# Router coefficients expert-major in the scratch, each expert's row loaded in one transfer per token group

**Profile.** One profiled execution on the slowest core, in us unless ns is written; L12 is line 12 of the kernel. 1 busy time (PEld: TensorE's weight loads), 2 busy tenths in 40 slices (PEclk: granted clock), 3 DMA queues, 4 the chain that ended last, 5 costly groups with the idle time before them and its releaser, 6 DMA issues. The chain is left out here.

```text
span 893.3 us, 11412 instructions; the slowest of 8 cores (887.4 to 893.3 us)
## 1 busy us (share of the span) xinstructions
PE 661.6 (74%) x3707; PEld 517.9 (58%) x3707; DVE 591.5 (66%) x1349; ACT 459.7 (51%) x1077; POOL 281.0 (31%) x388
## 2 busy tenths in 40 slices
PE   1967799996986529999999537629713698972887
PEld 1756699995765418777778314424203586751665
DVE  3688677874597316777777758865999434534576
ACT  1364666662374408888888245428601222322775
POOL 2284000001384001111110098746478711022430
PEclk9987999999695859999999856758955556995789
DMA  3630000000000123234442000001120311006021
GB/s 84 178 73 1 1 1 1 2 1 1 3 1 1 22 42 48 43 49 48 47 47 38 1 0 0 0 2 31 44 53 12 88 27 22 2 1 188 7 57 44
DMA packets 65066, 29.28 MB, mean 33 GB/s; under 512 B 27304, under 2 KB 62064, under 8 KB 65008
## 3 DMA queue, kind: packets, MB, share of 16 engines
q1 hardware_dynamic: 58608, 26.75, 15.9%
q10 hardware_dynamic: 6400, 1.81, 1.0%
HBM read 25.06 MB, written 3.49 MB: 32 GB/s over the span
## 5 line engine op out<-in xcount | busy, mean ns | idle before, releaser
L858 DVE TENSOR_TENSOR ffn_hl<-ffn_hf,ffn_hh 128x512 fp32r<-128x512 f32 x160 | 118.6, 774 | 51.2 <-ACT ffn_hh L949 49.4
L943 ACT ACTIVATE ffn_hf<-psum,b1T 128x512 f32<-128x512 f32 x160 | 108.6, 685 | 66.8 <-PE psum L75 65.6
L75 PE MATMUL psum<-ffn_xh,ffn_w1h 128*128 128x512 f32 x160 | 68.0, 425 | 37.8 <-DVE ffn_hl L858 37.8
L949 ACT ACTIVATE ffn_hh<-ffn_hf 128x512 fp32r<-128x512 f32 x160 | 95.6, 623 | 0.0
L75 PE MATMUL psum<-ffn_xl,ffn_w1h 128*128 128x512 f32 x160 | 65.9, 412 | 0.0
L75 PE MATMUL psum<-ffn_xh,ffn_w1l 128*128 128x512 f32 x160 | 65.5, 409 | 0.0
L75 PE MATMUL psum<-ffn_hh,ffn_w2h 128*128 128x512 f32 x160 | 65.2, 408 | 0.0
L75 PE MATMUL psum<-ffn_hh,ffn_w2l 128*128 128x512 f32 x160 | 64.2, 401 | 0.0
L75 PE MATMUL psum<-ffn_hl,ffn_w2h 128*128 128x512 f32 x160 | 63.9, 399 | 0.0
L903 POOL TENSOR_TENSOR ffn_w1l<-expert_w,ffn_w1h 128x512 fp32r<-128x512 f32 x8 | 10.3, 1294 | 163.2 <-ACT ffn_w2h L934 163.2
L594 DVE TENSOR_TENSOR attn_pTl<-psum,attn_pTh 128x512 fp32r<-128x512 f32 x64 | 42.3, 684 | 28.8 <-ACT attn_pTh L685 28.8
(11 more groups left out here) (362 smaller groups left out, 1831.2 us busy)
## 6 DMA issues: line engine op xcount, KB each, us to landing
ffn_coef_rows<-coef_scratch SPq DMA_DIRECT2D x8, 1024.0 KB, 29.0
expert_w<-in_L_ffn_w_dram SPq DMA_DIRECT2D x2, 1024.0 KB, 7.8
expert_w<-in_L_ffn_w_dram SPq DMA_DIRECT2D x8, 256.0 KB, 7.6
gd_expert_w<-in_L_ffn_w_dram SPq DMA_DIRECT2D x2, 1024.0 KB, 7.9
gd_expert_w<-in_L_ffn_w_dram SPq DMA_DIRECT2D x8, 256.0 KB, 7.4
ffn_coef_rows<-coef_scratch SPq DMA_DIRECT2D x8, 256.0 KB, 4.9
X<-in_x_dram SPq DMA_DIRECT2D x4, 256.0 KB, 7.1
L_blocks<-sc_Lt SPq DMA_DIRECT2D x32, 32.0 KB, 1.7
```

The lines of the kernel that those rows point to most:

```text
L75: ins = pe_nc.tensor.matmul(out, a, b, start=(start and n == 0), stop=(stop and n == 2), skip_group_check=skip)
L858: nc.vector.tensor_tensor(hl[:, n % 2, c, :], hf[:, c, :], hh[:, n % 2, c, :].bitcast(F32), ALU.subtract)\
L943: nc.scalar.activation(hf[:, c, :], psum[:, HB[c], :], ACT.Relu, bias=W.b1T[:, e * FC + c:e * FC + c + 1]).then_inc(hf_ready, 1)
L949: nc.scalar.activation(hh[:, n % 2, c, :], hf[:, c, :], ACT.Copy).then_inc(hh_ready, 1)
```

**Timings so far.**

- time, median of 3: 896.34 us (894.7 to 896.36)
- profiled execution: span: 893.3 us on the slowest core, 887.4 to 893.3 over the cores
- TensorE matmul busy: 661.6 us (74%)
- VectorE busy: 591.5 us (66%)
- ScalarE busy: 459.7 us (51%)
- GpSimd busy: 281.0 us (31%)
- main DMA queue: 58,608 packets, 26.75 MB, 15.9% of 16 engines' span

**Computes.**

```python
def _L1_ffn_ref(x, gate_w, gate_b, w1, b1, w2, b2):
    B, S, H, F, E, K = (4, 256, 128, 512, 8, 2)
    xf = x.reshape(-1, Hh)
    gate = jax.nn.softmax(xf @ gate_w + gate_b)
    topv, topi = jax.lax.top_k(gate, K)
    topv = topv / topv.sum(-1, keepdims=True)
    combine = (jax.nn.one_hot(topi, gate.shape[-1], dtype=xf.dtype) * topv[..., None]).sum(1)
    def body(acc, p):
        w1e, b1e, w2e, b2e, ce = p
        h = jax.nn.relu(xf @ w1e + b1e)
        y = h @ w2e + b2e
        return (acc + y * ce[:, None], None)
    out, _ = jax.lax.scan(body, jnp.zeros_like(xf), (w1, b1, w2, b2, combine.T))
    return out.reshape(Bb, Ss, Hh)
...
x = x + 0.5 * _L1_ffn_ref(_layernorm(x), ...)
x = x + _L1_attn_ref(_layernorm(x), ...)
x = x + 0.5 * _L1_ffn_ref(_layernorm(x), ...)
```

**Patch.** The router's coefficient tile is [partition, expert, tile] instead of [partition, tile, expert] in both expert stages of this kind, so after the transpose a scratch row is numbered expert first. The read of one expert's row becomes, in place of one broadcast transfer with its 512-byte pieces spread over the scratch, one broadcast transfer per group of 4 tiles, whose source is 2,048 contiguous bytes. Each such transfer has its own semaphore, and `combine` waits for that of its group. In ffn1 a row is then four transfers, in ffn2 one.

```diff
--- before.py
+++ after.py
@@ -182,7 +182,8 @@
         self.lg, self.ex = sb("logits", [P, T, E]), sb("exps", [P, T, E])
         self.one, self.two, self.tmp = (sb(n, [P, T, E]) for n in ("one", "two", "tmp"))
         self.top, self.tot, self.pick = (sb(n, [P, T]) for n in ("top", "total", "pick"))
-        self.coef = sb("coef", [P, T, E])
+        self.coef = sb("coef", [P, T, E] if biases else [P, E, T])
+        self.coef_flat = self.coef[:].rearrange("p a b -> p (a b)")
         self.coefT = sb("coefT", [T * E, P])
         if biases:
             self.bdiag = sb("bdiag", [T * E, T * D])
@@ -262,7 +263,8 @@
         chain.link(v.tensor_tensor(one[:], one[:], ex[:], ALU.mult))
         chain.link(v.tensor_reduce(self.tot[:], one[:], AX.X, ALU.add))
         chain.link(v.reciprocal(self.top[:], self.tot[:]))
-        v.scalar_tensor_tensor(self.coef[:], one[:], 0.5, self.each(self.top[:]), ALU.mult, ALU.mult)\
+        v.scalar_tensor_tensor(self.coef[:].rearrange("p e t -> p t e"), one[:], 0.5, self.each(self.top[:]),
+                               ALU.mult, ALU.mult)\
             .then_inc(self.coef_ready, 1)
         dve.wait_ge(self.coef_ready, 1)
 
@@ -337,8 +339,7 @@
 
         nc = self.nc
         pe.wait_ge(self.coef_ready, 1)
-        nc.tensor.transpose(self.psum[0:self.tiles * E, self.CT, 0:P], self.coef[:].rearrange("p t e -> p (t e)"),
-                            self.ident[:]).then_inc(self.ct_ready, 1)
+        nc.tensor.transpose(self.psum[0:self.tiles * E, self.CT, 0:P], self.coef_flat, self.ident[:]).then_inc(self.ct_ready, 1)
 
     def tensor_bias(self, pe, g):
 
@@ -840,7 +841,7 @@
         weighted, total = sb("weighted", [P, GW]), sb("totals", [P, G, GW])
         last = sb("stats_out", [P, GT, 6])
         coef_stored = sem("coef_stored")
-        cb_loaded = [sem("cb_loaded0"), sem("cb_loaded1")]
+        cb_group = [[sem("cb_loaded%d_%d" % (i, g)) for g in range(G)] for i in range(2)]
         w_high, w_low = sem("w_high"), sem("w_low")
         up_ready, hf_ready, hh_ready, hl_ready = sem("up_ready"), sem("hf_ready"), sem("hh_ready"), sem("hl_ready")
         y_ready, y_used, total_ready = sem("y_ready"), sem("y_used"), sem("total_ready")
@@ -862,7 +863,7 @@
 
                     e, g = divmod(n, G)
                     dve.wait_ge(y_ready, n + 1)
-                    dve.wait_ge(cb_loaded[e % 2], (e // 2 + 1) * 16)
+                    dve.wait_ge(cb_group[e % 2][g], (e // 2 + 1) * 16)
                     if e >= 1:
 
                         dve.wait_ge(total_ready, n)
@@ -913,9 +914,10 @@
                     if e >= 2:
 
                         sp.wait_ge(y_used, (e - 1) * G)
-                    src = coef_dram.rearrange("(t e) p -> e t p", e=E)[e:e + 1]
-                    sp.dma_start(cb[:, e % 2, :].rearrange("p (o t q) -> p o t q", o=1, q=P),
-                                 src.partition_broadcast(P)).then_inc(cb_loaded[e % 2], 16)
+                    for g in range(G):
+                        src = coef_dram[e * ro.tiles + g * GT:e * ro.tiles + (g + 1) * GT].rearrange("t p -> (t p)")
+                        sp.dma_start(cb[:, e % 2, g * GW:(g + 1) * GW], src.partition_broadcast(P))\
+                            .then_inc(cb_group[e % 2][g], 16)
                 if out is not None:
                     for g in range(G):
                         tiles = slice(g * GT, (g + 1) * GT)
```

**Estimate beforehand.** The prediction took TensorE to bound the steady state, with the first row's wait stalling it. It took 25 us (first stall), 2 (clock) and 2 (last stage), 29 in all, off 896.3: 867.5 us, range 863 to 873.

**Outcome.** The edit saved 3.0% of the run time.

| | before | after |
|---|---|---|
| time, median | 896.35 us | 867.84 us |
| ratio, after to before (95% interval) | | 0.9696 (0.9674 to 0.9718) |
| span of the profiled execution, slowest core | 893.3 us | 866.1 us |
| ffn1, median of 8 cores (lowest to highest) | 229.4 us (226.9 to 230.1) | 202.2 us (200.5 to 206.5) |
| between the two expert stages, range of 8 cores | 316.7 to 322.7 us | 318.8 to 323.0 us |

A forecast was written before the change was run, and what follows sets the result against it.

The forecast's parts named there:

- The stall behind the first row: First expert stage: TensorE, idle 27.72 us behind the first combine, resumes near 305 instead of 330.3 us, saving 25 us.
- When the first quarter lands: First expert stage: the first 256 KB of row 0 land an estimated 3.5 to 5 us after issue.
- The clock behind the first stall: First expert stage: without the long wait TensorE keeps its clock, saving 1 to 2.5 us more.
- The last stage: Last expert stage: its row in 2 KB pieces lands 1.5 to 2.5 us sooner, saving as much.
- perhaps a little clock: Last expert stage: a possible further gain in clock from the sooner landing, given no size.
- The sum: Whole kernel: 25 + 2 + 2 = 29 us off 896.3.
- What matters is how soon the first quarter of row 0 lands: First expert stage: the first combine need wait only for 256 KB; later 1,024 KB row loads hide behind the experts.
- The strongest way to the other side: Quarters take 7.6 us each in turn, seven experts wait 7 us each, kernel ends near 918; chance of slower 0.02.
- The extra issues: Both expert stages: the four issues per row lie on the idle DMA-issuing queue; no cost was put in the sum.

**Why the prediction was right in its time and partly wrong in its reasons.**

**The outcome and its main cause.** The kernel went from 896.35 to 867.84 us. What made it slow before was the broadcast read of an expert's coefficient row from a DRAM scratch: 2,048 pieces of 512 bytes whose sources lie 4,096 bytes apart. Such a row took 29.0 us to land, and VectorE and TensorE stood still for the first of them. With the scratch rows padded from 512 to 640 bytes and nothing else changed, so that the pieces lie 5,120 bytes apart, that kernel took 874.29 us, 22 of the 28.5 us gained. With the expert-major layout alone, one transfer per row, it took 868.47 us. With the four transfers alone it took 880.07 us. With the new layout, one transfer per row, and 4,096 bytes put back between the pieces, the first wait came back (31.6 us) and the kernel took 923 to 927 us. So the layout carries the gain, mostly because it ends the distance of 4,096 bytes, and the split is nearly redundant beside it.

**The stall behind the first row: right.** The prediction took 25 us from TensorE's idle time of 27.72 us in the first expert stage (ffn1) while expert 0's row (row 0) was awaited. On the slowest core after, 4.76 us of idle time are left, 23 us less; on core 2, the slowest before, the longest wait is 1.1 us. The whole stage lost 27.2 us in the median of the cores, 23.1 on core 3 (229.6 to 206.5) and 29.2 on core 2 (229.7 to 200.5).

**When the first quarter lands: its estimate too early on the cores that set the time.** The quarter of row 0 that the first combine needs was put at 3.5 to 5 us after issue, from a transfer of the same size that ran with little behind it. On the eight cores the combine started 3.2 to 6.9 us after the issue. The eight transfers of two rows are issued back to back. With the other transfers held until the first had landed, it was 3.3 to 3.8 us on seven cores and 4.6 on one, and the kernel took 865.98 us, which its interval does not tell from 867.84.

**The clock behind the first stall: right in kind, uneven in size.** The prediction gave 1 to 2.5 us for the clock that TensorE would not lose. Before, TensorE's granted clock stood at 0.50 (1.2 GHz) in the stall, and the 10 us after it had 33 weight loads against 43 at 1.00. After, core 2 stayed at 1.00, and its stretch from the first combine to the end of the stage went from 171.5 to 168.9 us. Core 3, idle for 4.76 us, had 36 at a clock of 0.79, so it got back 3 loads, under 1 us, and that stretch stayed as long as it was (171.0 and 171.2 us).

**The last stage: under-sized, mostly by the clock.** 2 us were given for an earlier landing, and "perhaps a little clock" without a size. The stage (ffn2) went from 66.4 to 62.2 us in the median, 4.2 us, and on core 2, from which the prediction read its wait of 5.95 us, from 65.9 to 60.8, 5.1 us. Of these, 2.9 lie ahead of the stage's first combine (28.0 to 25.1 us) and 2.2 behind it (37.9 to 35.7). Behind it TensorE's clock had been at 0.65 for 8 us, with 22 weight loads, and was now at 1.00, with 32. Over the eight cores the waits before were 5.8 to 9.0 us, and after 4.1 to 5.3, so core 2 was also among those that waited least.

**The sum: near by luck.** The terms were read from core 2 and added up to 29 us. Core 2 gained 34.6 us, and was then no longer the slowest. The kernel's time passed to a core on which the first quarter landed late and the clock still fell, and core 3 gained only 23.5. The slowest core of one kernel against the slowest of the other gave 28.5.

**"What matters is how soon the first quarter of row 0 lands": the step that failed.** It credited the gain to waiting for 256 KB and not for 1,024, took the rate of the transfers for granted, and counted packets as the only thing about the layout. With as many packets as before, 58,608 in that queue, but the pieces of a row 640 bytes apart, a row landed in 6.0 us and the kernel took 872.61 us. With contiguous rows the whole row is fast (4.6 us), and the four transfers are worth 2.4 us of the first stage (204.6 against 202.2) and nothing that the total resolves. The rows before the change already held the hint: 1,024 KB took 29.0 us and 256 KB of the same pieces 4.9, six times the time for four times the bytes, while expert weights moved 1,024 KB in 7.8:

```profile
expert_w<-in_L_ffn_w_dram SPq DMA_DIRECT2D x2, 1024.0 KB, 7.8
```

The comparison of two transfers of like size gave nearly the right number without the right reason.

**The strongest way to the other side, quarters at 7.6 us one after another and a kernel near 918 us: did not happen.** They landed in 3.7 us in the median, and no later combine of the first stage waited for a row. The extra issues cost nothing that shows, as was said.

**A like effect at larger distances.** The Trainium skill, page "DMA: Bandwidth & Descriptors", section "Latency and other measured facts", has copies between HBM tensors slow down as the pitch from one partition's row to the next goes up in powers of two, from 207 GB/s at 512 KiB to 103 at 4 and 8 MiB, and calls the mechanism an inference. Here a power of two is slow at 4,096 bytes, between the pieces that every partition reads: 29.0 us for a row, 8.0 us at 5,120 bytes, and 30.9 us when an expert-major scratch was given the distance of 4,096 again. The page has padding by 192 bytes doing nothing at 4 MiB and by 4 KiB restoring the rate; here 1,024 bytes more between pieces were enough. That both have one mechanism is shown by no run here.

**What stays open.** Why a distance of 4,096 bytes is slow; only 640, 4,096 and 5,120 bytes were measured, and whether other powers of two do the same is not known. It costs more when different experts' rows also lie at multiples of 4,096 bytes (923 to 927 us). That fits a collision of reads with each other, within a core or between the eight, but the scratch was also eight times as long there, and none of these was tested by itself.

**What to carry to other kernels.**

When a DRAM read is far below the rate of the others of its size, look at its source addresses before its size: here 128 bytes of padding per row of a scratch tensor were worth 22 of 28.5 us, without a new layout. To split a load so that the first user waits for less is worth something while the load is slow; once it is fast, it does little. Where a wait behind a transfer is on the path, read it on all cores: the slowest core had 5.95 us here and others up to 9.0, and the core that was slowest before is not the one that is slowest after. Price the clock behind a short stall too, as 4 us of idle time in the last stage cost about 2 us more behind it. Holding back what is queued right behind the piece that is waited for made its landing more even over the cores (3.3 to 4.6 us against 3.2 to 6.9), though no gain in time is resolved.

**What was not expected of the hardware.**

- Broadcast reads of 512-byte pieces 4,096 bytes apart ran at 35 to 37 GB/s on a core with all eight at work, 1,024 KB in 29.0 us, with the 16 DMA engines 0.26 to 0.36 busy; the changed kernel reached 285 GB/s at 0.74. The same number of pieces 5,120 bytes apart took 8.0 us, and 640 bytes apart 6.0 us; contiguous, 4.6 us.
- With every scratch row at a multiple of 4,096 bytes, a 256 KB load took 13.2 us where it had taken 4.9 with the same distance between its own pieces and a scratch an eighth as long.
- On one core a TensorE stall of 4.76 us was followed by a granted clock of 0.79 over 10 us, on another one of 1.1 us by 1.00. In the last stage, on core 2, 4.04 us were followed by 0.65 over 8 us and 1.8 us by 1.00.
